# Gather-and-maximum graph layer: two chunks of edges through every stage together, sixteen gather slots

### What is the reference?

```python
h = jnp.maximum(_layernorm(x, axis=-1), 0.0)
e_feat = jnp.concatenate([h[src], h[dst], edge_attr], axis=-1)   # (412500, 96)
hid = jax.nn.relu(e_feat @ W1 + b1)                              # W1 (96, 64)
v = hid @ W2 + b2                                                # W2 (64, 32)
x_cand = jax.ops.segment_max(v, dst, num_segments=12500)
out = x + jnp.maximum(x_cand, h)
```

### Which lines change?

Each stage now takes two chunks in one step, so there are 202 steps, the last with one chunk, and the instructions of ScalarE and several of VectorE have twice the width. GpSimd gathers the same 3224 times, but into a ring of 16 slots that hold gathered rows alone, and waits once per two chunks. The attributes come transposed from DRAM straight into `feat_t`, so a chunk needs two transposes instead of four, and ScalarE's copy of the attributes goes. The rows that mark the ends of runs stay in SBUF, transposed once by TensorE before the loop. The loads go out when the stage that last read their place is done. The bias is added in place in PSUM. `place_edges` of a step now stands behind `split_ends` and waits for the first layer of the step before.

```diff
-PRE = 3
-AHEAD = 4
+UNROLL = 2 * RING
+TWO = 2
+UP = UNROLL // TWO
+IDX = 4 * RING
+PRE = 5
...
-        feat = sb("feat", [P, RING, COLS, 2 * D])
-        attr_ring = sb("attr_ring", [P, AHEAD, COLS * D])
-        idx = sb("idx", [P, 2 * RING, COLS], I32)
-        loc_ring = sb("loc_ring", [P, RING, ANY], BF16)
-        keep_ring = sb("keep_ring", [P, RING, 2 * P], BF16)
-        end_ring = sb("end_ring", [P, RING, COLS], BF16)
+        feat = sb("feat", [P, UNROLL, COLS, D])
+        idx = sb("idx", [P, IDX, COLS], I32)
+        end_all = sb("end_all", [P, C, COLS], BF16)
+        ident_half = sb("ident_half", [P, P], BF16)
         term_ring = sb("term_ring", [P, RING, P])
-        edge_hot = sb("edge_hot", [P, 2, 2, 2 * P])
+        edge_hot = sb("edge_hot", [P, 2, 4 * P])
         end_hot = sb("end_hot", [P, 2, COLS, WIN], F32R)
-        feat_t = sb("feat_t", [P, 2, 4 * P])
-        hidden = sb("hidden", [P, 2, 2, 2, P])
+        feat_t = sb("feat_t", [P, RING, 4 * P])
...
+        def wide(i, v):
+            return min(TWO, C - TWO * v) if known(i) else TWO
+        def is_chunk(i, c):
+            return not known(i) or c < C
+        def load_rows(eng, s, half, count):
+            lo = FOUR * half
+            hi = lo + count
+            eng.dma_start(loc_ring[:, lo:hi, :].rearrange("p c e -> p (c e)"),
+                          loc_dram[:, bass.ds(s, count), :].rearrange("r c e -> r (c e)").unsqueeze(1)
+                          .broadcast_to([2, WIN, count * ANY])).then_inc(s_aux[half], 16)
+            eng.dma_start(feat_t[2 * D:P, lo:hi, :].rearrange("p c e -> p (c e)"),
+                          attr_rows[:, s * AW:(s + count) * AW] if known(s)
+                          else attr_rows[:, bass.ds(s * AW, count * AW)]).then_inc(s_aux[half], 16)
...
+            def load_terms(s, half, count):
+                for slot in range(FOUR):
+                    first = sp.value_load(firsts[0:1, bass.ds(s + min(slot, count - 1), 1)], min_val=0, max_val=N - 1)
...
+            def group(i, g):
+                sp.wait_ge(S["hid_sum"], i * UNROLL + 2 * g + 2)
+                if g % 2 == 0 and is_chunk(i, FOUR * g + 3 * RING):
+                    load_idx(i * (UNROLL * 2 * COLS) + (FOUR * g + 3 * RING) * COLS, (g // 2 + 3) % 4)
+                count = min(FOUR, C - FOUR * (g + 2)) if known(i) else FOUR
+                load_terms(i * (UNROLL * 2) + FOUR * g + 2 * FOUR, g % 2, count)
+                sp.wait_ge(S["run_ready"], i * UNROLL + 2 * g + 2)
+                load_keep(i * (UNROLL * 2) + FOUR * g + 2 * FOUR, g % 2, count)
...
-            def step(i, v):
-                slot = v % RING
-                if v % RING == 0:
-                    pool.wait_ge(s_idx[v // RING % 2], i * 16 + (v // (2 * RING) * 16 + 16))
-                if not known(i) or v >= RING:
-                    pool.wait_ge(S["feat_turned"], i * (2 * RING) + (v - RING + 1))
+            def step(i, c):
+                slot = c % UNROLL
+                if c % RING == 0:
+                    pool.wait_ge(s_idx[c // RING % 4], i * 16 + (c // IDX * 16 + 16))
+                if c % TWO == 0 and (not known(i) or c >= UNROLL):
+                    pool.wait_ge(S["feat_turned"], i * UNROLL + ((c - UNROLL) // TWO + 1))
                 pool.sem_inc(S["chunk_begun"], 1)
                 for k in range(COLS):
                     nc.gpsimd.indirect_dma_start(
-                        feat[:, slot, k, 0:D], None, h_dram,
-                        bass.IndirectOffsetOnAxis(ap=idx[:, v % (2 * RING), k:k + 1].bitcast(U32), axis=0),
+                        feat[:, slot, k, :], None, h_dram,
+                        bass.IndirectOffsetOnAxis(ap=idx[:, c % IDX, k:k + 1].bitcast(U32), axis=0),
                     ).then_inc(s_gather[slot], 16)
-            for v in range(RING + PRE):
-                step(0, v)
-            with pool.Fori(0, PAIRS) as i:
-                for u in range(2 * RING):
-                    step(i, RING + PRE + u)
-            for v in range(RING + PRE + 2 * RING * PAIRS, C):
-                step(0, v)
+            begin = UNROLL + (C - UNROLL) % IDX
+            for c in range(begin):
+                step(0, c)
+            with pool.Fori(0, (C - begin) // IDX) as i:
+                for u in range(IDX):
+                    step(i, begin + u)
...
             def turn_features(i, v):
-                slot, turn = v % RING, i + v // RING
-                pe.wait_ge(s_gather[slot], turn * (16 * COLS) + 16 * COLS)
-                if not later(i, v):
-                    pe.wait_ge(S["attr_set"], 1)
-                for c in range(4):
-                    to = 2 * P * (c % 2) + P * (c // 2)
-                    mm = pe.transpose(ps_feat[:, to:to + P],
-                                      feat[:, slot, 2 * c:2 * c + 2, :].rearrange("p a k -> p (a k)"), ident[:])
+                n = wide(i, v)
+                for c in range(TWO * v, TWO * v + n):
+                    slot = c % UNROLL
+                    pe.wait_ge(s_gather[slot], i * TURN + (c // UNROLL * TURN + TURN))
+                    for b in range(2):
+                        to = 2 * P * (c % TWO) + P * b
+                        mm = pe.transpose(ps_feat[:, to:to + P],
+                                          feat[:, slot, Q * b:Q * b + Q, :].rearrange("p q d -> p (q d)"), ident[:])
                 mm.then_inc(S["feat_turned"], 1)
...
             def first_layer(i, v):
-                slot, two = v % RING, v % 2
-                pe.wait_ge(S["feat_t_ready"], i * RING + v + 1)
-                pe.matmul(ps_hid[:], w1_blk[:], feat_t[:, two, :], start=True, stop=False, skip_group_check=True)
-                pe.wait_ge(S["edge_hot_ready"], i * RING + v + 1)
-                pe.matmul(ps_hid[:], term_ring[:, slot, :], edge_hot[:, two, :, :].rearrange("p b c -> p (b c)"),
-                          start=False, stop=True, skip_group_check=True).then_inc(S["hid_sum"], 1)
+                pe.wait_ge(S["edge_hot_ready"], i * UP + v + 1)
+                pe.wait_ge(S["feat_t_ready"], i * UP + v + 1)
+                for c in range(wide(i, v)):
+                    slot = (TWO * v + c) % RING
+                    pe.matmul(ps_hid[:, c, :], w1_blk[:], feat_t[:, slot, :], start=True, stop=False,
+                              skip_group_check=True)
+                    mm = pe.matmul(ps_hid[:, c, :], term_ring[:, slot, :], edge_hot[:, c, :],
+                                   start=False, stop=True, skip_group_check=True)
+                mm.then_inc(S["hid_sum"], 1)
             def second_layer(i, v):
-                two = v % 2
-                pe.wait_ge(S["hid_ready"], i * RING + v + 1)
+                n = wide(i, v)
+                pe.wait_ge(S["hid_ready"], i * UP + v + 1)
                 for r in range(2):
-                    mm = pe.matmul(val_sums[HID * r:HID * r + HID, :], w2_blk[:],
-                                   hidden[:, two, r, :, :].rearrange("p b n -> p (b n)"), start=True, stop=True,
-                                   skip_group_check=True)
+                    mm = pe.matmul(ps_val[HID * r:HID * r + HID, 0:n * 2 * P], w2_blk[:], hidden[:, 0:n, r, :],
+                                   start=True, stop=True, skip_group_check=True)
                 mm.then_inc(S["val_sum"], 1)
             def turn_ends(i, v):
-                two = v % 2
-                pe.wait_ge(S["run_ready"], i * RING + v + 1)
-                for b in range(2):
-                    mm = pe.transpose(ps_ends[:, P * b:P * b + P], running[:, two, b, :], ident[:])
+                if not later(i, v):
+                    pe.wait_ge(S["check_step"], 7)
+                pe.wait_ge(S["run_ready"], i * UP + v + 1)
+                for c in range(wide(i, v)):
+                    for b in range(2):
+                        to = 2 * P * c + P * b
+                        mm = pe.transpose(ps_turned[:, to:to + P], running[:, c, b, :], ident[:])
                 mm.then_inc(S["ends_turned"], 1)
             def pick_ends(i, v):
-                two = v % 2
-                pe.wait_ge(S["ends_split"], i * RING + v + 1)
-                for b in range(2):
-                    for half in range(2):
-                        mm = pe.matmul(ps_pick, ends[half][:, two, b, :],
-                                       end_hot[:, two, Q * b:Q * b + Q, :].rearrange("p q n -> p (q n)"),
-                                       start=(b == 0 and half == 0), stop=(b == 1 and half == 1))
+                pe.wait_ge(S["ends_split"], i * UP + v + 1)
+                for c in range(wide(i, v)):
+                    for b in range(2):
+                        for half in range(2):
+                            mm = pe.matmul(ps_picked[:, Q * WIN * c:Q * WIN * c + Q * WIN], ends[half][:, c, b, :],
+                                           end_hot[:, c, Q * b:Q * b + Q, :].rearrange("p q n -> p (q n)"),
```

(168 more changed lines are left out.)

195 lines of the change are left out of this document (80 added, 115 removed).

### What does the profiler show before the change?

One profiled execution on the slowest core, in us unless ns is written; L12 is line 12 of the kernel. 1 busy time (PEld: TensorE's weight loads), 2 busy tenths in 40 slices (PEclk: granted clock), 3 DMA queues, 4 the chain that ended last, 5 costly groups with the idle time before them and its releaser, 6 DMA issues.

```text
span 4133.4 us, 34275 instructions
## 1 busy us (share of the span) xinstructions
PE 2297.3 (56%) x7428; PEld 1166.7 (28%) x7428; DVE 1346.8 (33%) x3353; ACT 955.8 (23%) x1853; POOL 3086.3 (75%) x3253
## 2 busy tenths in 40 slices
PE   2455555555555555555555565555555555555555
PEld 1222222222223222222222232222222222222223
DVE  6333332333233333333323332333333333233324
ACT  3222222222222222222222222222222222222221
POOL 6777777777777777777777777777777777777775
PEclk9777777777677777767777777777777777777777
DMA  7333322222222322222222323222222222223222
GB/s 188 66 59 60 53 55 52 52 54 52 57 49 54 52 51 55 52 57 49 54 52 51 56 51 56 49 54 52 51 55 52 56 50 54 52 51 56 51 50 32
DMA packets 317490, 232.90 MB, mean 56 GB/s; under 512 B 142857, under 2 KB 264703, under 8 KB 317476
## 3 DMA queue, kind: packets, MB, share of 16 engines
q0 software_dynamic: 103680, 53.11, 14.6%
q1 hardware_dynamic: 184708, 126.81, 10.2%
q10 hardware_dynamic: 29088, 52.83, 4.6%
HBM read 220.39 MB, written 12.13 MB: 56 GB/s over the span
## 4 chain that ended last, share of the span: by engine, by line
POOL 67%; issue 22%; DMA 4%; DVE 2%; SPq 2%; PE 2%; POOLq 0%; ACT 0%; DVEq 0%
POOL feat L409 67%; DMA feat<-h_rows,idx 3%; SPq L278 1%; PE ps_feat L467 1%; DMA end_ring<-end_rows 1%; DVE keep_stage L773 0%; SPq L277 0%; PE ps_picked L518 0%; SPq L238 0%; DVE feat L914 0%; POOLq L406 0%; PE ps_spare L478 0%; DVE running L815 0%; PE ps_val L498 0%; SPq L331 0%
## 5 line engine op out<-in xcount | busy, mean ns | idle before, releaser
L409 POOL DMA_INDIRECT feat<-h_rows,idx x3224 | 3069.7, 952 | 1009.4 <-issue 970.9
L467 PE MATMUL ps_feat<-ident,feat 128*128 128x128 f32 x1612 | 377.6, 377 | 1465.5 <-DMA feat<-h_rows,idx 1465.3
L848 DVE TENSOR_TENSOR best<-ps_picked,best 32x64 f32 x1612 | 356.1, 221 | 2274.9 <-PE ps_picked L518 2258.7
L467 PEld LDWEIGHTS ps_feat<-ident,feat 128*128 128x128 f32 x1612 | 244.8, 187 | 1554.0 <-DMA feat<-h_rows,idx 1552.9
L488 PE MATMUL ps_hid<-feat_t,w_blk 128*128 128x512 f32 x806 | 624.7, 870 | 9.3 <-ACT feat_t L645 9.3
L645 ACT COPY feat_t<-ps_feat 128x512 f32<-128x512 f32 x403 | 236.3, 586 | 1618.1 <-PE ps_feat L467 1616.2
L635 ACT ACTIVATE hidden<-ps_hid,b_col 128x512 f32<-128x512 f32 x403 | 277.0, 687 | 1089.4 <-PE ps_hid L490 1089.4
L490 PE MATMUL ps_hid<-edge_hot,term_ring 128*128 128x512 f32 x806 | 485.2, 688 | 34.9 <-DVE edge_hot L823 34.9
L518 PE MATMUL ps_picked<-end_hot,ends 128*128 128x256 f32 x1612 | 444.0, 420 | 1.6 <-DVE ends L836 1.3
L518 PEld LDWEIGHTS ps_picked<-end_hot,ends 128*128 128x128 f32 x1612 | 334.1, 288 | 263.7 <-issue 247.4
L498 PE MATMUL ps_val<-hidden,w_blk 128*64 128x256 f32 x1612 | 396.5, 586 | 0.2
(11 more groups left out here) (93 smaller groups left out, 340.1 us busy)
## 6 DMA issues: line engine op xcount, KB each, us to landing
feat<-h_rows,idx POOLq DMA_INDIRECT x3224, 2.4
attr_ring<-attr_cols_in ACTq DMA_DIRECT2D x201, 256.0 KB
loc_ring<-loc_rows SPq DMA_DIRECT2D x100, 512.0 KB
term_ring<-term_rows SPq DMA_DIRECT2D x404, 64.0 KB
keep_ring<-keep_rows SPq DMA_DIRECT2D x100, 256.0 KB
term_rows<-best SPq DMA_DIRECT2D x3, 1792.0 KB
idx<-src_cols_in SPq DMA_DIRECT2D x51, 32.0 KB
end_ring<-end_rows SPq DMA_DIRECT2D x100, 8.0 KB
```

Source lines behind the costliest of these rows:

```text
L409: nc.gpsimd.indirect_dma_start(feat[:, slot, k, 0:D], None, h_dram, bass.IndirectOffsetOnAxis(ap=idx[:, v % (2 * RING), k:k + 1].bitcast(U ...
L467: mm = pe.transpose(ps_feat[:, to:to + P], feat[:, slot, 2 * c:2 * c + 2, :].rearrange("p a k -> p (a k)"), ident[:])
L848: mm = nc.vector.tensor_tensor(col, ps_pick[D * q:D * q + D, WIN * q:WIN * q + WIN], col, ALU.max)
```

### How fast was the old version?

| | us |
|---|---|
| median of three runs | 4137.27 (4134.15 to 4145.15) |
| profiled execution, its own time | 4135.24 |
| profiled execution, span | 4133.4 |
| busy GpSimd (POOL) | 3086.3 |
| busy TensorE (PE) | 2297.3 |
| busy VectorE (DVE) | 1346.8 |
| busy ScalarE (ACT) | 955.8 |
| granted TensorE clock | 0.744 of full speed |

### Faster or slower?

Slower: a run takes 0.65% more time than it did.

The kernel with the change takes 4163.42 us (median of 8 runs, 4160.83 to 4165.76) against 4136.82 us before (8 runs, 4132.14 to 4145.15). The ratio is 1.0065, with a 95% interval of 1.0054 to 1.0076: slower by about 27 us. The profiled execution took 4169.45 us itself, some 6 us above that median, with a span of 4167.6 us at a granted TensorE clock of 0.679.

A forecast was written before the change was run, and what follows sets the result against it. The prediction took GpSimd's 3224 gathers to bound the kernel at an unchanged pace. From 4137.3 us, -7.6 us for the starting stall and +4 us for the drain gave about -3.6 us: 4134 us, between 4124 and 4146.

The forecast's parts named there:

- Gathers bound the kernel, and their number stays: GpSimd in the loop: its 3224 back-to-back gathers set the time and stay the same in number, keeping about 4040 us.
- the gathers keep their pace: Gathers in the loop: each stays at 0.94 to 0.95 us of work plus 0.30 us of issue.
- the strongest way to the other side: VectorE's wider operations disturb GpSimd: each gather 0.01 us longer, about 4166 us; slower by over 0.3% had chance 0.07.
- The stall at the start: GpSimd's wait for a freed slot while the pipeline starts: about 7.6 us, which sixteen slots should take away.
- The drain: Work behind the last gather, to the last update of best: grows from 14.6 us by some 4 us with pairs.
- The prediction's sum of -3.6 us: Whole kernel: -7.6 us for the stall at the start plus 4 us for the drain, counted from 4137.3 us.

### Why was the prediction wrong?

The prediction was 4134 us with a range of 4124 to 4146. The kernel took 4163.42 us.

**The main cause.** The comparison on VectorE that builds the one-hot matrix of destinations became 1024 columns wide, in a form that keeps GpSimd's gathers from going on, and all else in the kernel waits for the gathers. In the loop, gathers that overlap it cost 46 us over their usual duration in the trace after and 14 us in the trace before. That is the +32 us in GpSimd's busy time (3069.7 to 3102.0 us), in a profiled execution that was itself 6 us slower than the median. The medians say the same: with another form of the comparison, at which no gather is late, the kernel after gained about 41 us and the kernel before about 13, and the difference of 28 us is the whole of the 27 us between the two. With the comparison issued as two operations of 512 columns, and all else of the change kept, the ratio to the kernel before fell from 1.0065 to 1.0014. With its second operand in PSUM instead of a scalar in SBUF it took VectorE longer (1.21 us instead of 0.77), no gather of the loop was late, and the ratio was 0.9965. That edit changed the operation, its speed and the source of the second operand together, so which of them frees the gathers is open. The lower granted clock of TensorE is not the cause: it was 0.68 in this fastest form as well as in the slowest.

**Gathers bound the kernel, and their number stays: right.** 3224 gathers before and after, back to back in both.

**That the gathers keep their pace: the step that failed.** The prediction took the 0.94 to 0.95 us of a gather as fixed and checked only whether the other engines had room. But GpSimd was held up by VectorE at a moment, not for lack of room: VectorE was busy for 29% of the span, and one gather in 18 was late, by 0.27 us on average. What it named as the strongest way to the other side, VectorE's wider operations making each gather 0.01 us longer and the time 4166 us, is what happened in the mean, which went from 952 to 962 ns. It gave a time slower by over 0.3% a chance of 0.07. The trace of the kernel before already showed it: a gather of 1.12 us that started 0.18 us into a comparison of 0.49 us, and 97 gathers over 1.0 us in the loop, while the mean of 952 ns hid them behind a median of 947.

**Why half as many operations cost three times as much.** A comparison of 512 columns took 0.49 us, one of 1024 took 0.74. The delay is what is left of the comparison when the gather needs its turn. The longest excess was about 0.25 us before and 0.53 us after. So a late gather cost more, 0.27 us on average instead of 0.11, and a comparison made a gather late more often, 173 of 201 times instead of 128 of 401. Together that is six times as much per comparison, and half the count leaves three times as much. With starts spread evenly over the gather's period the delays of the two traces give about 13 us before and 38 after. The remaining 8 us come from where the starts lay. With the comparison alone paired, and the rest of the kernel as before, the late gathers cost 27 us and the kernel 17 us more, because many of its starts fell where little is lost.

**What the Trainium skill says of it.** The Trainium skill, "SBUF — State Buffer", section "Who interferes with whom", says that VectorE and GpSimd share one pair of ports to SBUF, and that an operation of VectorE in a mode with two ports contends with GpSimd for it: whichever comes first has the pair for its whole instruction. The Trainium skill, "VectorE: DVE Perf Modes", section "Why PSUM operands drop a tier", says that an operand in PSUM rules that mode out. The traces agree in kind: 0.25 us more for 512 more columns in the fast form (0.49 to 0.74), 0.52 us in the other (0.69 to 1.21), and late gathers beside the first alone. That this comparison runs in such a mode is inferred from its speed; no trace names the mode. On the whole instruction the traces differ from the first page: a comparison that started 0.04 us after a gather delayed neither, though they ran side by side for 0.75 us:

```profile
2841.92 0.95 POOL L430 DMA_INDIRECT feat<-h_rows,idx  x1 [0.31 <-issue]
2841.96 0.75 DVE L841 TENSOR_SCALAR edge_hot<-dst_rows,place 128x1024 f32<-128x1024 bf16 x1
```

**The stall at the start: right.** The prediction read one real wait of about 7.6 us for a freed slot out of 19.5 us of waits, and that sixteen slots end it. The longest such wait is now 0.3 us, and the gaps ahead of gathers are 7.6 us shorter in all.

**The drain: right in kind, too small.** The prediction added 4 us for the last pair, and 9.3 were measured. From the last gather to the last update of the maxima it went from 14.6 to 21.7 us, and the final stage from 29.7 to 31.9. The prediction summed the growth of single operations for one pair. Three rounds of updates of the maxima stand behind the last gather: before three single chunks, after two pairs and the last chunk. From the last gather to the first round it took 4.8 us before and 6.2 after, from the first to the second 4.4 and 8.2, from the second to the third 4.4 and 6.4. So the second interval alone grew by 3.7 us, near the 4 predicted, and the other two were left out. In the second round the updates began 2.4 us after the split, behind a pick of eight matmuls, where it was 0.9 us before. In the third, with a single chunk and four matmuls as before, it was still 2.0 us against 1.4, so the pair's longer pick isn't all of it. Of the final stage's 2.2 us, 2.0 lie in GpSimd's closing DRAIN instruction, which ends just ahead of the span: 10.5 us instead of 8.6, and the same in the other two traces of the paired kernel and of the unpaired one. No run took the drain apart, so these are readings of the traces, and what lengthened the DRAIN is open.

**What the change is worth without collisions.** With the same slower form of the comparison in both kernels, the paired one took 4113.55 us and the unpaired one 4115.34. The gaps ahead of gathers shrank by 10.4 us there and the part behind the last gather grew by 8.8, so they nearly cancel. The prediction's sum of -3.6 us comes close to the -1.8 us between these two times, but its terms were 7.6 for the stall and 4 for the drain, and that two errors cancel here is partly luck. The smaller instruction counts of TensorE, VectorE and ScalarE bring nothing that these times show; those engines wait for gathers.

### What carries over to other kernels?

Where GpSimd issues the gathers that set the time, look for gathers longer than the median and at what VectorE does beside them, before pairing or widening VectorE's operations. There a slower form of an operation can be the better one: 0.44 us more on VectorE per pair took 1% off the kernel after. Merging operations on engines that wait for the gathers anyway brought no time here and lengthened the drain.

### What did the hardware show that was not expected?

- A gather of 0.94 us isn't vulnerable all the time. How late it was follows from the end of the comparison alone: one that had started over 0.1 us before the gather delayed it by its end less 0.13 us, and one that started 0.10 to 0.47 us into the gather delayed it by its end less 0.83 us where that is over nothing, so that the gather ended 0.12 us after the comparison. Both ends count from the gather's start (each rule holds within 0.015 us for the late gathers of the traces before and after). Comparisons that started in the last 0.08 us before a gather, or in the first 0.05 us of it, delayed nothing. So comparisons that started 1.1 us into a gather, and ended 0.59 us into the next, made that next one 0.46 us late; those that started at 0.4 and ended at 1.14 made the same gather 0.31 us late.
- It works the other way as well: comparisons that started 0.47 to 0.71 us into a gather left that gather alone and all ended 1.46 us after its start, as if held until 0.72, and so took up to 0.99 us instead of 0.74. In the kernel before they ended at 1.19 and took up to 0.73 instead of 0.49.
- The scan, the split and the one-hot matrix of run ends, which read PSUM, take 0.69 to 1.22 us for a pair, and with the comparison in its other form no gather of the loop exceeded 0.96 us beside them.
- The same kernel took 4136.82 us on one chip and 4127.88 us on another, and the median gather 0.947 and 0.944 us.
